# Expert steps of a mixture-of-experts layer: the first weights come by a SyncE transfer instead of a ScalarE copy

## What was changed

Four buffers `w1s` replace the two, and SyncE fills them three steps ahead by a transfer from `w1T`, with the expert's number loaded on SyncE; a buffer is refilled when the gelu that read its bias is done. ScalarE's copy, its load of the expert's number and its wait for the routing go. TensorE loads the number for `down` at the start of a step, ahead of `turn` and `up`, and not behind the wait for the gelu. `b_exp`, used in layer b, now shares its memory with `hT`.

```diff
@@ -83,6 +83,8 @@
 
     E_UNROLL = 8
     AHEAD = 6
+    W_BUFS = 4
+    W_AHEAD = 3
     E_STEPS = -(-((2 * HT * P + E * (SLOTS - 1)) // SLOTS) // E_UNROLL) * E_UNROLL
     ROWS = E_STEPS * SLOTS
     SUB = SLOTS // P
@@ -165,7 +167,7 @@
         step_exp = sb("step_exp", [P, HALVES, E_STEPS], I32)
         ts = sb("ts", [P, E_UNROLL, SUB, D])
         tT = sb("tT", [P, 2, SLOTS])
-        w1s = sb("w1s", [P, 2, W1C])
+        w1s = sb("w1s", [P, W_BUFS, W1C])
         hT = sb("hT", [P, 2, HC, SLOTS])
         o_sb = sb("o_sb", [P, E_UNROLL, SUB, D])
 
@@ -173,7 +175,7 @@
         VW = HEADS // 4 * (P + HD)
         b_xn = xn
         b_xnT = sb("b_xnT", [P, S])
-        b_exp = sb("b_exp", [P, 2 * S])
+        b_exp = hT[:, 0, :, :].rearrange("p c s -> p (c s)")
         qk = sb("qk", [P, 2, 2, S])
         zc = sb("zc", [P, S])
         qz = sb("qz", [P, S])
@@ -243,7 +245,7 @@
         e_loaded = [sem(f"e_loaded{k}") for k in range(E_UNROLL)]
         e_turned = sem("e_turned")
         e_turned_copied = sem("e_turned_copied")
-        e_w1_copied = sem("e_w1_copied")
+        e_w1_loaded = [sem(f"e_w1_loaded{j}") for j in range(W_BUFS)]
         e_up_done = sem("e_up_done")
         e_gelu_done = sem("e_gelu_done")
         e_down_done = sem("e_down_done")
@@ -291,6 +293,10 @@
             per = 16 // E_UNROLL
             return 16 * call * (E_STEPS // E_UNROLL) + (m - k) * per
 
+        def w_rounds(call, m, j):
+
+            return 16 * call * (E_STEPS // W_BUFS) + (m - j) * (16 // W_BUFS)
+
         def plain_v(b, t, rows=P):
 
             return vx[0:rows, b, t, :].rearrange("p (k z) -> p k z", k=4)[:, :, 0:P].rearrange("p k (g c) -> p g k c", g=4)[
@@ -354,6 +360,11 @@
                     sp.dma_start(exp_rows[h][bass.ds(m * SLOTS, SLOTS), :].rearrange("(p s) d -> p s d", s=SUB),
                                  o_sb[:, k, :, :]).then_inc(e_stored[k], 16)
 
+                def load_w1(m, j, h=h, n0=n0):
+                    e = sp.value_load(step_exp[0:1, h, bass.ds(m, 1)], min_val=0, max_val=E - 1)
+                    wait(sp, e_gelu_done, n0 + m - (W_BUFS - 1))
+                    sp.dma_start(w1s[:, j, :], tile_of(w1T, e)).then_inc(e_w1_loaded[j], 16)
+
                 def wait_scattered(h):
                     sp.wait_ge(scattered[h], 16 * 2 * HT * (call // HALVES + 1))
 
@@ -365,8 +376,18 @@
                         if m + AHEAD == E_STEPS:
                             wait_scattered(1)
                         load(m + AHEAD - E_STEPS, (k + AHEAD) % E_UNROLL, 1, n0 + E_STEPS)
+                    if not isinstance(m, int) or m + W_AHEAD < E_STEPS:
+                        load_w1(m + W_AHEAD, (k + W_AHEAD) % W_BUFS)
+                    elif h == 0:
+                        if m + W_AHEAD == E_STEPS:
+                            sp.wait_ge(r_routed, call + 2)
+                        load_w1(m + W_AHEAD - E_STEPS, (k + W_AHEAD) % W_BUFS, 1, n0 + E_STEPS)
                     store(m, k)
                 if h == 0:
+                    sp.wait_ge(ewT_done, 1)
+                    sp.wait_ge(r_routed, call + 1)
+                    for m in range(W_AHEAD):
+                        load_w1(m, m)
                     wait_scattered(0)
                     if call == HALVES:
                         sp.wait_ge(b_scored, 8 * HALVES * B_STEPS)
@@ -625,19 +646,22 @@
                         last = nc.tensor.transpose(ps[:, k % 2, s * P:(s + 1) * P], ts[:, k, s, :], ident[:, :])
                     last.then_inc(e_turned, 1)
 
-                def up(m, b):
+                def up(m, k):
+                    b, j = k % 2, k % W_BUFS
                     pe.wait_ge(e_turned_copied, n0 + m + 1)
-                    pe.wait_ge(e_w1_copied, n0 + m + 1)
+                    pe.wait_ge(e_w1_loaded[j], w_rounds(call, m, j) + 16)
                     wait(pe, e_gelu_done, n0 + m - 1)
                     for c in range(HC):
-                        last = nc.tensor.matmul(ps[:, 2 + b, c * SLOTS:(c + 1) * SLOTS], w1s[:, b, c * P:(c + 1) * P],
+                        last = nc.tensor.matmul(ps[:, 2 + b, c * SLOTS:(c + 1) * SLOTS], w1s[:, j, c * P:(c + 1) * P],
                                                 tT[:, b, :], start=True, stop=True)
                     last.then_inc(e_up_done, 1)
 
-                def down(m, b):
+                def expert_of(m):
+                    return pe.value_load(step_exp[0:1, h, bass.ds(m, 1)], min_val=0, max_val=E - 1)
+
+                def down(m, b, e):
                     pe.wait_ge(e_gelu_done, n0 + m + 1)
                     wait(pe, e_biased, n0 + m - 1)
-                    e = pe.value_load(step_exp[0:1, h, bass.ds(m, 1)], min_val=0, max_val=E - 1)
                     for s in range(SUB):
                         for c in range(HC):
                             last = nc.tensor.matmul(ps[:, 4 + b, s * P:(s + 1) * P], hT[:, b, c, s * P:(s + 1) * P],
@@ -645,14 +669,17 @@
                     last.then_inc(e_down_done, 1)
 
                 def step(m, k):
+                    if not is_at(m, 0):
+                        e = expert_of(m - 1)
                     if not isinstance(m, int) or m + 1 < E_STEPS:
                         turn(m + 1, (k + 1) % E_UNROLL)
-                    up(m, k % 2)
+                    up(m, k)
                     if not is_at(m, 0):
-                        down(m - 1, (k + 1) % 2)
+                        down(m - 1, (k + 1) % 2, e)
+                pe.wait_ge(r_routed, call + 1)
                 turn(0, 0)
                 run_steps(pe, E_STEPS, E_UNROLL, step)
-                down(E_STEPS - 1, 1)
+                down(E_STEPS - 1, 1, expert_of(E_STEPS - 1))
 
             def layer_b(h):
 
@@ -924,9 +951,6 @@
                     act.wait_ge(e_turned, n0 + m + 1)
                     wait(act, e_up_done, n0 + m - 1)
                     nc.scalar.copy(tT[:, b, :], ps[:, b, 0:SLOTS]).then_inc(e_turned_copied, 1)
-                    e = act.value_load(step_exp[0:1, h, bass.ds(m, 1)], min_val=0, max_val=E - 1)
-                    wait(act, e_gelu_done, n0 + m - 1)
-                    nc.scalar.copy(w1s[:, b, :], tile_of(w1T, e)).then_inc(e_w1_copied, 1)
 
                 def residual(m):
 
@@ -935,14 +959,14 @@
                                          scale=res_scale[:, bass.ds(t, 1)]).then_inc(residual_added, 1)
 
                 def step(m, k):
-                    b = k % 2
+                    b, j = k % 2, k % W_BUFS
                     if not isinstance(m, int) or m + 1 < E_STEPS:
                         feed(m + 1, 1 - b)
                     act.wait_ge(e_up_done, n0 + m + 1)
                     wait(act, e_down_done, n0 + m - 1)
                     for c in range(HC):
                         last = nc.scalar.activation(hT[:, b, c, :], ps[:, 2 + b, c * SLOTS:(c + 1) * SLOTS], ACT.Gelu,
-                                                    bias=w1s[:, b, HID + c:HID + c + 1])
+                                                    bias=w1s[:, j, HID + c:HID + c + 1])
                     last.then_inc(e_gelu_done, 1)
 
                 def step_and_residual(m, k):
@@ -971,9 +995,9 @@
                     nc.scalar.copy(b_xnT[:, :], ps[:, 0, 0:S]).then_inc(b_turned_copied, 1)
                     act.wait_ge(b_projected, n0 + m + 1)
                     wait(act, b_features, n0 + m)
-                    nc.scalar.activation(b_exp[:, :], ps[:, 1, :], ACT.Relu, scale=-1.0).then_inc(b_negated, 1)
+                    nc.scalar.activation(b_exp, ps[:, 1, :], ACT.Relu, scale=-1.0).then_inc(b_negated, 1)
                     act.wait_ge(b_negated, n0 + m + 1)
-                    nc.scalar.activation(b_exp[:, :], b_exp[:, :], ACT.Exp, scale=-1.0).then_inc(b_exponential, 1)
+                    nc.scalar.activation(b_exp, b_exp, ACT.Exp, scale=-1.0).then_inc(b_exponential, 1)
 
                 def values(m, b):
                     wait(act, b_weighed, 2 * (n0 + m) - 2)
@@ -1054,7 +1078,6 @@
                         layer_b(h)
                     gates(rnd * HALVES + h)
                 for h in range(HALVES):
-                    act.wait_ge(r_routed, rnd * HALVES + h + 1)
                     experts(rnd * HALVES + h, h)
 
 
@@ -1377,7 +1400,7 @@
                     wait(dve, b_weighed, 2 * (n0 + m) - 2)
 
                     nc.vector.scalar_tensor_tensor(out=qk[:, b, :, :].rearrange("p a s -> p (a s)"), in0=ps[:, 1, :],
-                                                   scalar=0.0, in1=b_exp[:, :], op0=ALU.max, op1=ALU.add
+                                                   scalar=0.0, in1=b_exp, op0=ALU.max, op1=ALU.add
                                                    ).then_inc(b_features, 1)
                     dve.wait_ge(b_features, n0 + m + 1)
                     wait(dve, b_den_psum, n0 + m)

```

## The program it belongs to

```python
def _L0_ffn_ref(x, norm_weight, gate_w, w1, b1, w2, b2):
    t = x * rsqrt(mean(x * x) + RMS_EPS) * norm_weight
    tokens = t.reshape(-1, D)
    gate_scores, expert_idx = top_k(tokens @ gate_w.T, TOP_K)      # 8 experts, the best 2
    routing_weights = softmax(gate_scores)
    combine = zeros((T, E)).at[arange(T)[:, None], expert_idx].add(routing_weights)
    def body(acc, params):
        W1, B1, W2, B2, c = params
        h = gelu(tokens @ W1.T + B1)                               # hidden width 256
        o = h @ W2.T + B2
        return (acc + c[:, None] * o, None)
    out, _ = scan(body, zeros_like(tokens), (w1, b1, w2, b2, combine.T))
    return x + out

x = x + attn_a(layernorm(x))
x = x + ffn(layernorm(x))
x = x + attn_b(layernorm(x))
x = x + ffn(layernorm(x))
```

## The kernel as it stood

| what | us |
|---|---|
| time, median of three runs | 1160.4 |
| span of the profiled execution | 1161.9 |
| TensorE (PE) busy in the span | 900.5 |
| ScalarE (ACT) busy | 600.6 |
| VectorE (DVE) busy | 604.8 |
| GpSimd (POOL) busy | 575.5 |
| copy of the first weights on ScalarE (L929): 160 times, mean 0.408 | 65.2 |
| the two gelus of a step (L944): 320, mean 0.467 | 133.2 |
| scatter transfers issued by GpSimd (L461): 256, mean 0.973 | 249.1 |
| gather transfers issued by GpSimd (L472): 256, mean 0.957 | 245.0 |

### Its profile

The page is one execution under the profiler, slowest core; times in us unless marked ns, Lnnn a source line. Parts: engine busy times, 40 slices in busy tenths (PEclk is TensorE's granted clock), DMA queues, the critical chain, the costliest instruction groups (busy, mean ns, idle before and its releaser), DMA issues. The chain is left out here.

```text
span 1161.9 us, 24914 instructions
## 1 busy us (share of the span) xinstructions
PE 900.5 (77%) x7181; PEld 654.7 (56%) x7182; DVE 604.8 (52%) x1607; ACT 600.6 (52%) x1561; POOL 575.5 (50%) x616
## 2 busy tenths in 40 slices
PE   1965745999996699999996899999977999997000
PEld 0534324887875465666664566666655887885000
DVE  5756962111127477667774588677765111125213
ACT  1345344886884454445544455555535887884000
POOL 5303777772777777940000002774002774775774
PEclk9956966999998699989995799899976999999555
DMA  8800113554553121000000000110011554555322
GB/s 251 361 1 26 50 53 116 170 174 127 174 167 96 46 54 53 9 0 0 0 1 1 1 2 13 53 50 32 0 33 50 170 168 147 171 167 157 104 70 72
DMA packets 77438, 98.45 MB, mean 85 GB/s; under 512 B 14105, under 2 KB 65201, under 8 KB 76081
## 3 DMA queue, kind: packets, MB, share of 16 engines
q1 hardware_dynamic: 57952, 60.84, 16.6%
q0 software_dynamic: 16384, 33.59, 9.8%
q10 hardware_dynamic: 3024, 3.09, 0.9%
HBM read 45.04 MB, written 52.43 MB: 84 GB/s over the span
## 5 line engine op out<-in xcount | busy, mean ns | idle before, releaser
L461 POOL DMA_INDIRECT tok_rows<-t_rows,slot x256 | 249.1, 973 | 433.1 <-DVE slot L1300 356.0
L472 POOL DMA_INDIRECT got<-exp_rows,slot x256 | 245.0, 957 | 118.0 <-issue 76.5
L1321 DVE TENSOR_TENSOR o_sb<-ps,b_all 128x256 f32<-128x256 f32 x160 | 67.9, 424 | 279.7 <-PE ps L643 161.7
L643 PE MATMUL ps<-w2T,hT 128*128 x1280 | 182.8, 286 | 25.1 <-DVE o_sb L1321 13.7
L643 PEld LDWEIGHTS ps<-w2T,hT 128*128 128x128 f32 x1280 | 157.1, 192 | 72.8 <-issue 71.1
L1392 DVE TENSOR_TENSOR t_rows<-ps,causal 128x512 f32<-128x512 f32 x256 | 164.5, 677 | 41.9 <-PE ps L728 40.7
L633 PE MATMUL ps<-tT,w1s 128*128 128x256 f32 x640 | 168.3, 386 | 3.5 <-issue 1.5
L728 PE MATMUL ps<-qx,ts 128*64 128x256 f32 x1024 | 142.2, 399 | 1.6 <-DVE t_rows L1392 1.6
L944 ACT ACTIVATE hT<-ps,w1s 128x256 f32<-128x256 f32 x320 | 133.2, 467 | 5.5 <-PE ps L633 5.3
L633 PEld LDWEIGHTS ps<-tT,w1s 128*128 128x128 f32 x640 | 111.1, 194 | 13.4 <-issue 3.4
L929 ACT COPY w1s<-w1T 128x258 f32 x160 | 65.2, 408 | 54.9 <-issue 54.5
(11 more groups left out here) (183 smaller groups left out, 1313.7 us busy)
## 6 DMA issues: line engine op xcount, KB each, us to landing
ts<-tok_rows SPq DMA_DIRECT2D x160, 128.0 KB
exp_rows<-o_sb SPq DMA_DIRECT2D x160, 128.0 KB
tok_rows<-got SPq DMA_DIRECT2D x10, 1024.0 KB, 11.4
tok_rows<-t_rows,slot POOLq DMA_INDIRECT x256, 2.2
got<-exp_rows,slot POOLq DMA_INDIRECT x256, 2.5
out_x<-x SPq DMA_DIRECT2D x8, 512.0 KB, 3.3
got<-in_L_ffn_w ACTq DMA_DIRECT2D x1, 1024.0 KB, 13.5
b_all<-in_L_ffn_b ACTq DMA_DIRECT2D x1, 512.0 KB, 5.9
```

What stands on the lines that cost most here:

```text
L461: pool.indirect_dma_start(tok_rows[h], bass.IndirectOffsetOnAxis(ap=slot[:, k, h, t:t + 1], axis=0), t_rows[:, h, t, :], None).then_inc(sc ...
L472: pool.indirect_dma_start(got[:, k, t, :], None, exp_rows[h], bass.IndirectOffsetOnAxis(ap=slot[:, k, h, t:t + 1], axis=0)).then_inc(gathe ...
L643: last = nc.tensor.matmul(ps[:, 4 + b, s * P:(s + 1) * P], hT[:, b, c, s * P:(s + 1) * P], tile_of(w2T, e * HC + c), start=(c == 0), stop= ...
L1321: nc.vector.tensor_tensor(o_sb[:, k, :, :], ps[:, 4 + k % 2, 0:SLOTS].rearrange("p (s d) -> p s d", d=D), b2_all[:, bass.ds(e, 1), :].to_b ...
```

## Forecast, written ahead of the run

SyncE's queue (about 2.45 us a step) and late weights were to bound the expert steps: from 2.19 to about 2.4 us, 0.2 us over 160 steps, 32 us more, giving 1192 us, range 1136 to 1220.

## Measured

Run time went up by 5.4%.

The changed kernel takes 1213.95 us (median of four runs, 1208.27 to 1219.5) against 1156.56 us of the kernel before in the same comparison: a ratio of 1.0541, 95% interval [1.0487, 1.0594]. The change makes the kernel slower by 5.4%. (The ratio is worked out from the fast runs and not from the two medians, whose quotient is 1.0496.) The profiled execution of it has a span of 1215.0 us, 53.1 more than that of before.

A forecast was written before the change was run, and what follows sets the result against it.

The forecast's parts named there:

- SyncE would need about 2.45 us a step: Expert steps, SyncE's queue: three transfers 0.55 us apart plus a 0.8 us register load, more than a step takes now.
- the weights would also come too late: Expert steps: store to landed weights takes 4.5 us, up matmuls need them after about 4.4 us, so TensorE waits.
- The sum, 0.2 us over 160 steps, 32 us: Expert steps of both rounds: a step grows from 2.19 to about 2.4 us, adding 32 us.
- the second matmuls start late because they wait for the gelu: TensorE, expert steps: matmuls begin 1.09 us after the gelu; some 0.8 us register load, the rest the signal between engines.
- ScalarE's copy lay on the path: ScalarE, expert steps: removing a 0.41 us copy and a register load helps a step fall to about 2.0 us.
- loading the expert's number earlier on TensorE would help: TensorE, expert steps: register load moved ahead of the gelu leaves the path, helping a step fall to about 2.0 us.
- the second round would hide little: Second round: it can hide little of the 32 us loss, as its last gathers follow the expert steps' stores.
- The way to the other side: SyncE's register load short or overlapped: 2.0 us steps, first round gains 15 us, second about 5, 1140 us; faster: chance 0.2.

## Looking back

### Why the prediction was right, and where its size was off

The main cause of the slowdown is that the weights' transfer and its register load stand in SyncE's queue, which works through its instructions in order. That costs in two ways, almost equally long. With a third transfer and a register load in each step the queue comes round in 2.46 to 2.48 us even in a plain stretch, where TensorE can do a step in 2.0. And the transfer stands behind a store, so that the way from the store over the transfer to the matmuls that need it takes about 2.4 us a step (2.36 and 2.5 in two places of the kernel without the register load on SyncE). A step went from 2.23 to 2.60 us, and the kernel from 1156.6 to 1214.0 us. Issuing the same transfers from ScalarE's queue brought it to 1133.6 us, 0.983 of the time before, so the bytes are not the cause.

- **That SyncE would need about 2.45 us a step** (three transfers at 0.55 us and a register load of 0.8 us) was right: 2.46 to 2.48 us in a plain stretch. The three issues took 1.73 us and the register load with its address work 0.73, so the two terms were off by 0.08 and 0.07 us against each other.
- **That the weights would also come too late** (4.5 us from store to arrival, against 4.4 us until they are needed) was right as a second limit. In the changed kernel 1.76 us lie between a store's issue and that of the next weights (1.9 in the prediction), and the transfer took 2.08 to 2.91 us from issue to arrival (2.64) in the five places where the chain that ended last runs over it. With the register load taken off SyncE, that is with a fixed expert, the queue had slack again, but the kernel still took 1188.0 us. With eight buffers filled six steps ahead alone it took 1191.9 us. Only with both did it fall to 1127.4 us. The two limits stand so close that lifting either alone gives back less than half of the loss.
- **The sum, 0.2 us over 160 steps, 32 us, was too small.** The step at fault is the one from 2.45 to "about 2.4": the queue's bare 2.45 was rounded down, and the uneven steps were left out. With 2.45 it would have been 42 us. Against the 2.23 us of before, the changed steps took 2.60 us in the first round and 2.63 in the second, 29.5 and 31.5 us more. Twelve and fourteen steps took 3 us or more; in some of them SyncE needed 1.08 or 1.43 us for an issue that mostly takes 0.34 to 0.6 us. Why it did was not tried; the kernel before has at least five such issues too, of 1.23 to 1.86 us, so the change did not bring them. Some 6 us came back between the rounds, where TensorE's granted clock was 0.90 and not 0.88. The measured 1213.95 us lies 22 us above the 1192 predicted, inside the range of 1136 to 1220.
- **That the second matmuls start late because they wait for the gelu** (1.09 us from its end at 229.08 to their start at 230.17, some 0.8 of it a register load) was misread. In the kernel before TensorE runs its first matmuls between the two, and the gelu had ended 0.17 us before they began. That 0.8 us came near to the 0.73 measured on SyncE is luck, as it was taken from a gap that TensorE's own matmuls fill. They stand in the timeline of the kernel before as

```profile
229.25 1.03 PE L633 MATMUL ps<-tT,w1s 128*128 128x256 f32 x4
```

- **That ScalarE's copy lay on the path** was wrong. With the copy kept and TensorE's early register load alone, steps took 2.0 us and the kernel 1124.4 us, 0.975 of the time before. What held the step back before was TensorE's own register load between its first and its second matmuls. Taking the copy off ScalarE brought nothing that the early load had not brought: with SyncE's two limits lifted the kernel took 1127.4 us.
- **That loading the expert's number earlier on TensorE would help** was right, but in the changed kernel it is mostly hidden: putting the load back cost about 12 us, with overlapping intervals, where it is worth 29 us alone.
- **That the second round would hide little** was right. The last gathers, which need the stores of the last steps, began 53 us later.
- **The way to the other side**, a cheap register load on SyncE and 2.0 us a step, gave 1140 us. Its condition did not hold, and it would not have been enough: with no register load on SyncE at all the kernel still took 1188.0 us. Steps of 2.0 us and 1127.4 us came only with eight buffers filled six steps ahead as well.

The Trainium skill's page "DMA: Bandwidth & Descriptors", section "Issuing engines are not separate DMA queues", says that starting transfers from several engines saves only the sequencer's time, which it calls usually small beside the transfer. That time was not small here: the issue and the register work took 0.50 and 0.73 us of SyncE's round, against 2.08 to 2.91 us from issue to arrival, and moving them to ScalarE took 80 us off the changed kernel (1213.95 to 1133.64). Whether only that time is saved these runs do not separate, as the move also took the transfer out from behind SyncE's store.

### What to carry to other kernels

Before a transfer in an inner loop is given to a queue, add up what that queue already does in one round, by the distance of issue starts in the trace and with register loads counted in full, and compare the sum with the step; a queue that waits often in the waits view has room (147 waits for VectorE before), and one that has all but stopped waiting (32 after) may have become the bound. Then follow one transfer from what stands in front of it in the queue to the work that needs it; that way can be as long as the queue's own round. A change of two parts is worth measuring in halves: here one half gained 2.5%, and the whole lost 5.4%. Looking further ahead helped against latency; against the full queue it bought only a start.

### What the runs showed of the hardware

A register load is dearer than its own record. On SyncE in the changed kernel (shortest, median and longest in ns):

```profile
L364 SPq TENSOR_LOAD <-step_exp x160: 264/301/526, 106.8 to 1114.4; - x160
```

The load's record is 0.30 us, but with the register work for the address the stream lost 0.73 us. The page "DMA: Bandwidth & Descriptors" of the Trainium skill, section "Latency and other measured facts", gives a floor of about 600 ns for a `tensor_load`; the record here is half of that, and the full cost in the stream somewhat above it.

On TensorE the place of the load mattered. Between the first and the second matmuls of a step it cost 29 us of the kernel's time: with it moved to the start of the step, and ScalarE's copy kept, the kernel took 1124.4 us and not 1153.5. The loading of weights for the second matmuls stood idle 72.8 us before and 15.1 us after that move (page, part 5, before and then with the load moved; "issue" means that the profile shows nothing that it waited for):

```profile
L643 PEld LDWEIGHTS ps<-w2T,hT 128*128 128x128 f32 x1280 | 157.1, 192 | 72.8 <-issue 71.1
```

```profile
L645 PEld LDWEIGHTS ps<-w2T,hT 128*128 128x128 f32 x1280 | 168.0, 192 | 15.1 <-issue 7.0
```
